# Masked gram logits: 42 groups by wide 128-lane loads from the first, a last stage of 10 triples in three loads, and W from the Activation queue

**Trace summary.** One profiled execution on the slowest core, in us unless ns is written; L12 is line 12 of the kernel. 1 busy time (PEld: TensorE's weight loads), 2 busy tenths in 40 slices (PEclk: granted clock), 3 DMA queues, 4 the chain that ended last, 5 costly groups with the idle time before them and its releaser, 6 DMA issues.

```text
span 184.0 us, 2568 instructions
## 1 busy us (share of the span) xinstructions
PE 165.1 (90%) x374; PEld 66.7 (36%) x374; DVE 129.2 (70%) x146; ACT 118.4 (64%) x763; POOL 51.5 (28%) x61
## 2 busy tenths in 40 slices
PE   7849999999999999999999999999999996506993
PEld 7213334433333333334333343433343332102453
DVE  0226877887788787878887888788788873601892
ACT  2055677877687687768867886887688674600581
POOL 3021322332224222422332242234224322100350
PEclk9999999999999999999999999999999998855897
DMA  3999999999999999999999999999999999990000
GB/s 85 212 291 290 290 291 291 290 290 291 291 288 291 290 292 286 292 292 289 289 290 289 290 292 290 289 289 292 291 290 288 292 202 163 174 147 7 0 0 2
DMA packets 28320, 44.62 MB, mean 242 GB/s; under 512 B 1307, under 2 KB 8347, under 8 KB 28315
## 3 DMA queue, kind: packets, MB, share of 16 engines
q1 hardware_dynamic: 28313, 44.57, 93.4%
q10 hardware_dynamic: 2, 0.00, 0.0%
HBM read 44.56 MB, written 0.01 MB: 242 GB/s over the span
## 4 chain that ended last, share of the span: by engine, by line
PE 47%; SPq 26%; DMA 23%; DVE 2%; issue 1%
PE psum L192 46%; SPq L118 23%; DMA x_ring<-in_r_x_dram 12%; DMA x_end<-in_r_x_dram 11%; SPq L135 2%; DVE products L254 1%; PE psum L239 1%; SPq L128 1%; SPq L124 1%; DVE logits L306 0%; DVE end_logits L308 0%
## 5 line engine op out<-in xcount | busy, mean ns | idle before, releaser
L192 PE MATMUL psum<-x_ring,weights 120*120 120x512 f32 x320 | 147.3, 610 | 6.5 <-DMA x_ring<-in_r_x_dram 6.3
L315 ACT ACTIVATE products<-products 120x128 f32<-120x128 f32 x360 | 105.9, 295 | 48.8 <-DVE products L254 48.8
L254 DVE TENSOR_TENSOR products<-psum,x_ring 120x1024 f32<-120x1024 f32 x80 | 98.0, 1225 | 38.6 <-PE psum L192 35.0
L192 PEld LDWEIGHTS psum<-x_ring,weights 120*120 120x120 f32 x320 | 55.6, 184 | 97.6 <-issue 52.3
L171 POOL TENSOR_TENSOR products<-products 120x448 f32<-120x448 f32 x40 | 45.4, 1136 | 113.7 <-DVE products L254 113.7
L315 ACT ACTIVATION_READ_ACCUMULATOR products<-products (+1 forms) x360 | 67.2, 187 | 0.0
L258 DVE TENSOR_REDUCE lane_sums<-products 120x448 f32 (+1 forms) x40 | 24.4, 609 | 0.0
L192 PE MATMUL psum<-x_end,weights 120*120 120x512 f32 (+1 forms) x22 | 11.6, 692 | 8.4 <-DMA x_end<-in_r_x_dram 8.4
L297 DVE TENSOR_TENSOR end_products<-psum,x_end 120x512 f32<-120x512 f32 (+1 forms) x11 | 7.5, 679 | 9.5 <-PE psum L192 9.5
L315 ACT ACTIVATE end_products<-end_products 120x128 f32<-120x128 f32 x21 | 6.3, 302 | 12.1 <-DVE end_products L297 12.1
L192 PEld LDWEIGHTS psum<-x_end,weights 120*120 120x120 f32 x22 | 4.7, 219 | 15.5 <-DMA x_end<-in_r_x_dram 9.2
(11 more groups left out here) (14 smaller groups left out, 2.4 us busy)
## 6 DMA issues: line engine op xcount, KB each, us to landing
x_end<-in_r_x_dram SPq DMA_DIRECT2D x1, 2520.0 KB, 21.9
x_ring<-in_r_x_dram SPq DMA_DIRECT2D x4, 240.0 KB, 4.6
x_ring<-in_r_x_dram SPq DMA_DIRECT2D x39, 0.5 KB, 10.6
w_blocks<-in_L_rec_W_dram SPq DMA_DIRECT2D x3, 18.8 KB
x_end<-in_r_x_dram SPq DMA_DIRECT2D x1, 40.0 KB, 19.9
out_dram<-logits SPq DMA_DIRECT2D x1, 7.5 KB
out_dram<-end_logits ACTq DMA_DIRECT2D x1, 0.0 KB
out_dram<-end_logits SPq DMA_DIRECT2D x1, 0.5 KB
```

Of the source, the lines that this page charges most:

```text
L192: return nc.tensor.matmul(into, weights[:, :], moving, start=True, stop=True)
L254: nc.vector.tensor_tensor(products[:, prod, a:b, :], y[:, half, a:b, :], x_ring[0:LANES, slot, a:b, :], ALU.mult).then_inc(multiplied, 1)
L315: last = nc.scalar.activation(prods[:, j, :], prods[:, j, :], ACT.Copy, accum_out=lane_sums[:, bass.ds(first_sum + j * apart, 1)])
```

**Timings so far.**

| | us |
|---|---|
| median of 3 runs (lowest, highest) | 185.56 (184.88, 185.61) |
| the profiled execution, its own time | 185.76 |
| span of the profile | 184.0 |
| TensorE busy (x374) | 165.1 (90%) |
| VectorE busy | 129.2 (70%) |
| ScalarE busy | 118.4 (64%) |
| GpSimd busy | 51.5 (28%) |
| DMA: 44.62 MB, mean | 242 GB/s |

**Computes.**

```python
# x: (2048, 40, 128) float32, W: (40, 40) float32
mask = jnp.triu(jnp.ones((F, F)), k=1)
gram = jnp.einsum('bfd,bgd->bfg', x, x)
logit = jnp.einsum('bfg,fg->b', gram, W * mask)
return logit[:, None]
```

**Modification.**

`FIRST` goes from 4 to 6, so that 42 groups and not 40 go through the ring, and 10 triples stay for the end, with the two batches over as the eleventh column. Group 0 is read by one load of 128 lanes like the others. The end is read by three loads (four, four and two triples), each with its own semaphore; the third piece waits for the two batches over as well. The three loads of W are issued from ScalarE's queue, ahead of its sums. The logits of the groups are written from 112 rows of six triples where it was 128 rows of five, and the small matmuls wait for VectorE's last group product where they waited for an end product.

```diff
-    FIRST = RING - 2
+    FIRST = RING
     ROUNDS = (TRIPLES // G - FIRST) // RING
     GROUPS = FIRST + ROUNDS * RING
     END = TRIPLES - GROUPS * G
...
-    ROWS = 128
+    ROWS = 112
     PER = BULK // ROWS
...
-        head_loaded = [sem(f"head_loaded_{i}") for i in range(len(HEADS))]
...
-        end_loaded = sem("end_loaded")
+        end_loaded = [sem(f"end_loaded_{i}") for i in range(len(ENDS))]
...
-            for k in range(K):
-                sp.dma_start(w_blocks[k * F:(k + 1) * F, :].rearrange("g (c f) -> g c f", c=K),
-                             w.rearrange("g (c f) -> g c f", c=1).broadcast_to([F, K, F])).then_inc(w_loaded, 16)
-
-            for i, (a, b) in enumerate(HEADS):
-                sp.dma_start(x_ring[0:LANES, 0, a:b, :], x_triples[:, bass.ds(2 * a, b - a, 2), :])\
-                  .then_inc(head_loaded[i], 16)
-            for s in range(1, RING):
-                load(s, s // 2, s % 2)
-            for g in range(RING, GROUPS):
-                sp.wait_ge(multiplied, (g - RING + 1) * STEPS)
+            for g in range(GROUPS):
+                if g >= RING:
+                    sp.wait_ge(multiplied, (g - RING + 1) * STEPS)
                 load(g % RING, g // 2, g % 2)
-            sp.dma_start(x_end[:, 0:END, :], x_triples[:, GROUPS * G:TRIPLES, :]).then_inc(end_loaded, 16)
+            for i, (a, b) in enumerate(ENDS):
+                b = min(b, END)
+                sp.dma_start(x_end[:, a:b, :], x_triples[:, GROUPS * G + a:GROUPS * G + b, :])\
+                  .then_inc(end_loaded[i], 16)
 
             sp.wait_ge(end_cleared, 1)
-            sp.dma_start(x_end[0:REST * F, END, :], x_rest).then_inc(end_loaded, 16)
+            sp.dma_start(x_end[0:REST * F, END, :], x_rest).then_inc(end_loaded[-1], 16)
...
             pe.wait_ge(weights_ready, 1)
-            for i, (a, b) in enumerate(HEADS):
-                pe.wait_ge(head_loaded[i], 16)
-                last = columns(y[:, 0, a:b, :], x_ring[0:LANES, 0, a:b, :])
-                if b % STEP == 0:
-                    last.then_inc(y_ready, 1)
-            for g in range(1, FIRST):
+            for g in range(FIRST):
                 pe.wait_ge(x_loaded[g], 16)
                 group(g % 2, g, (g - 2) * STEPS if g >= 2 else None)
             with pe.Fori(0, ROUNDS) as r:
                 for i in range(RING):
-                    slot = (FIRST + i) % RING
-
-                    pe.wait_ge(x_loaded[slot], r * 16 + (32 if 0 < slot < FIRST else 16))
-                    group((FIRST + i) % 2, slot, (r * RING + FIRST + i - 2) * STEPS)
-            pe.wait_ge(end_loaded, 32)
+                    pe.wait_ge(x_loaded[i], r * 16 + 32)
+                    group(i % 2, i, (r * RING + FIRST + i - 2) * STEPS)
             for i, (a, b) in enumerate(ENDS):
+                pe.wait_ge(end_loaded[i], 16 if b <= END else 32)
...
-            pe.wait_ge(end_multiplied, len(ENDS) - BANKS + 2)
+            pe.wait_ge(multiplied, GROUPS * STEPS)
...
+            for k in range(K):
+                act.dma_start(w_blocks[k * F:(k + 1) * F, :].rearrange("g (c f) -> g c f", c=K),
+                             w.rearrange("g (c f) -> g c f", c=1).broadcast_to([F, K, F])).then_inc(w_loaded, 16)
+
             for g in range(FIRST):
                 group_sums(g % PRODS, g, g // 2, g % 2)
```

**Forecast.** Transfers (3.62 us a load) and TensorE (3.65 us a group) were taken to run nearly level: 6.7 + 42 x 3.65 = 160.0, end pieces 162.6, span 168.0, time 169.7, plus 0.8: 170.5 us, range 168 to 175.

**Outcome.** The edit saved 7.3% of the run time.

| | before | after |
|---|---|---|
| median, us (lowest, highest; runs) | 185.31 (184.88, 185.61; 4) | 171.51 (171.39, 171.57; 4) |
| span of the profile, us | 184.0 | 169.7 |
| TensorE idle ahead of an `x_end` matmul | 8.4 | 0.0 |
| DMA, mean over the span | 242 GB/s | 264 GB/s |

The ratio is 0.9269, with a 95% interval of 0.924 to 0.9297: 13.8 us faster. The forecast was 170.5 in a range of 168 to 175.

What follows compares the result with a forecast made beforehand.

Steps and rivals of the forecast that it cites:

- the steady pace: Steady stretch: transfers at 290 GB/s, 3.62 us a 128-lane load; TensorE 3.65 us a group; neither changes.
- the two ends: Start and end of the kernel: group 1 lands 2.4 us earlier, at 10.3; three last pieces end at 162.6.
- Its term for the end: After the ring: 22 matmuls of 11.62 us, held back until 167.38, become three last pieces needing 2.6 us at full clock.
- The terms themselves: Whole kernel: ring done at 160.0, last pieces at 162.6, span 168.0, time 169.7 us before the added 0.8.
- the sum had 5.4: Behind TensorE's last matmul on x: 5.0 us to the span's end as before, plus 0.4 for two more summing matmuls.
- The 0.8 us: Allowance added to the total for a late W or a clock below full, 0.78 from 156 to 162 us before.
- a late W: Start: W shares the engines with the first wide load and may come up to 3 us later than at 3.4.
- The last group: End of the ring: 42 groups of 3.65 us from 6.7 end at 160.0 us.
- the landing of the first load: Start: first wide load issued at 0.8, landing at 1.2 + 1.9 + 3.6 = 6.7 us.
- The last bytes of the end: End loads: last 0.65 MB, at 151 to 190 GB/s, land 3.5 to 4.3 us behind group 41, at about 160.
- The 3.65 us a group: Steady stretch: TensorE's pace, from group 1 at 12.68 us to group 38 at 147.71.
- The worst case: Wide loads from the first, beside W, at 4.05 us each instead of 3.62: 187 us; slower given 0.01.

**Why the prediction was right.**

**The main cause.** The kernel before read its last 42 triples by a single load and waited for all of it. TensorE stood idle for 8.4 us, and only then did the 22 matmuls of these triples run, for 11.6 us, partly at half clock, with no transfer left to run beside them. The change leaves 10 triples for the end: their load is in before TensorE is done with the last ring group, the idle time is 0, and 6 matmuls of 2.52 us remain. TensorE is done with x 15.1 us earlier. With 42 groups alone, and nothing else of the change, the kernel took 173.39 us where the kernel before took 185.18. That it is the wait, more than the rate of the load, was shown on the kernel before: with its end read by eleven loads and eleven waits it took 171.44 us, with the same eleven loads and one wait for all 181.99. So of what that split gave, 10.5 us come from work that runs under the transfer, and 3.0 from faster transfers.

**The parts are not a sum.** Splitting the end load gave 13.7 us in the kernel before and nothing in the changed one (171.74 us with one end load, 171.51 with three). Moving 32 triples into wide loads gave 11.8 alone. Either one removes the same exposed tail.

**The total (170.5 against 171.51).** The forecast held the steady pace fixed and moved the two ends; that was right, since both kernels stream at 290 GB/s. Its term for the end, that 22 matmuls behind an idle wait become six without one, is what the traces show. Part of the closeness is luck. The terms themselves gave 169.7 us, 1.8 below the measured time: TensorE was done with the ring 1.4 us later than the sum had it, and the stretch behind TensorE's last matmul on x grew to 5.8 us where the sum had 5.4, since it left out the 1.03 us that the summing matmuls now wait for VectorE. The 0.8 us that brought the forecast to 170.5 were set aside for a late W or a low clock at the end, and neither showed at the end.

**The last group (160.0 us forecast for TensorE's end on it, 161.38 measured).** In the sum group 0 landed at 6.7 us and TensorE took 3.65 us for each of 42 groups from there. Two terms were mis-sized, the landing of the first load and that of the last. The first wide load landed 6.7 us after its issue at 0.87, at 7.6, where the sum had 5.9 us. From there to the last but one, at 153.1, the loads landed 3.64 us apart, but the last landed at 157.7, 4.7 us behind it: of the last four ring loads the median took 10.6 us from issue to landing and the last one 11.8. By then the end loads were running behind it, and from 155 us on the rate was 177 to 193 GB/s. The loads behind it are what delays it: when only the end load of the kernel before was split, its last ring load took 11.4 us in place of 12.8, and TensorE got that group at 151.79 us in place of 153.59. The time from issue to landing of the last four ring loads, in the kernel after, in the kernel before, and in the kernel before with the end load split:

```profile
DMA to landing us min/median/max: 10.2/10.6/11.8
DMA to landing us min/median/max: 10.4/10.7/12.8
DMA to landing us min/median/max: 10.4/10.7/11.4
```

The last bytes of the end landed at 159.9 us, as forecast (about 160). So the last ring load and the end loads shared the engines; what went to the one was missing from the other.

**TensorE's pace.** The 3.65 us a group that the forecast took for TensorE was the pace of the data. A group of eight matmuls takes 3.41 us at full clock, eight times the 0.427 that 22 of them took on average in 9.39 us. TensorE began at 8.30, after group 0 had landed at 7.6. Near the end it loads its weights for group 40 at 153.18, just behind the landing of that group's load at 153.1, although the row names VectorE as what ended the wait. So its late start had been made up for.

```profile
153.18 0.28 PEld L186 LDWEIGHTS psum<-x_ring,weights 120*120 120x120 f32 x2 [0.74 <-DVE products L241]
```

**The late W.** The forecast let W come up to 3 us later than at 3.4; it came at 7.9, 4.5 us later, just behind the first wide load, beside which it runs. The Trainium skill says in "DMA: Bandwidth & Descriptors", under "Issuing engines are not separate DMA queues", that transfers issued from different engines run on the same 16 DMA engines and interleave, and that a second issuing engine saves only issue time. The traces agree on both: W came only at 7.9 us, and the x loads were issued 1.4 us sooner (0.87 against 2.26). With W back on SyncE's queue, ready at 3.6 us, the kernel took 172.83 us, 1.3 more. The late W costs next to nothing, since the first wide load was in only at 7.6 and the end is set by the transfers.

**The clock.** The forecast put 0.8 us aside for a late W or a clock below full at the end. At the end the clock stayed at 1.00 until TensorE was done with x. The last idle time before that is 0.98 us, and the drop to 0.50 that the kernel before shows from 154.6 us on, behind its idle 2.18 us and again in its idle stretch, does not come. At the start TensorE worked at half pace until 13.4 us; that cost nothing, since the data set the pace later.

**The worst case** was wide loads at 4.05 us from the first. They kept 282 GB/s and more with W beside them, and 290 from 8 us on. What would have cost far more is the width: the same ring loads with 120 lanes take 5.06 us a group, and the kernel 236.72 us.

**What to carry to other kernels.**

Where the last stage of a streamed kernel waits for one large load, count twice: the idle time until it lands, and the work that then runs with nothing beside it. In this kernel either smaller loads with waits of their own or a smaller last stage removed both, and the second of them added nothing. At the start, put the first bulk load at the head of its queue and a small operand on another: if the stream sets the end and the compute engine is faster than the stream, a few microseconds of late start are made up for.

**What the hardware showed that was not expected.**

- **120 lanes against 128.** With the DRAM pattern unchanged, 128-lane loads moved in packets of 2 KB for the most part (24062 packets for 44.81 MB in all) at 290 GB/s, and 120-lane loads in packets of 512 bytes (83155 for 42.05 MB) at 180 to 194. Other numbers of lanes were not run. Reading eight unused lanes, 6.7% more bytes, made a group 3.6 us instead of 5.06. The Trainium skill, in "DMA: Bandwidth & Descriptors" under "Rules for kernel authors", gives 128 partitions and at least 1 MiB per DMA for the highest bandwidth. The trace agrees on the partitions: missing them by eight lanes cost a third of the rate.
- **Small loads were faster than one large one.** The same 42 triples of 120 lanes moved at 194 to 224 GB/s, over two kernels, as eleven loads of at most 240 KB, and at 164 to 179 as one load of 2520 KB. The same section of that page advises to coalesce many small transfers into a large one, above all under 64 KB; here, above that size, the measurement goes the other way. Why is open.
- **A half pace that the clock column does not show.** Weight loads of the first group stood 0.85 us apart until about 13 us and 0.43 after, while the clock column reads 1.00 for these stretches. The trace of the kernel after holds no clock record before 13.41 us, where its first one says 1.00, and the column reads 1.00 where no record stands. The idle 2.55 us ahead of the first group need not be the reason: the warm-up matmuls before them already ran at one pace to their end, 0.21 us apart, where those of the kernel before went over to 0.11 at its first clock record, at 4.45 us. So in the kernel after the clock seems not to have risen before 13.4 us. Where a record stands, the column agrees with the spacing: in the kernel before with its end in eleven loads and one wait for all, the clock reads 0.50 from 13 to 16 us and the weight loads are 0.85 us apart. The warm-up matmuls, after and before; the stretch of that run; and weight loads of the kernel after:

```profile
L200 PE MATMUL psum<-zeros 120*120 120x128 f32 x20 | 4.6, 428 | 1.1 <-DVE zeros L260 1.1
L206 PE MATMUL psum<-zeros 120*120 120x128 f32 x20 | 4.1, 389 | 1.1 <-DVE zeros L273 1.1
```

```profile
13.00:16.00 3.00, 3.00 (x5) 1.13 (x4) 0.35 (x1) 0.00 (x0) 0.00 (x0) 0.50 1.05 289
```

```profile
10.15 0.32 PEld L186 LDWEIGHTS psum<-x_ring,weights 120*120 120x120 f32 x1 [0.53 <-issue]
11.01 0.32 PEld L186 LDWEIGHTS psum<-x_ring,weights 120*120 120x120 f32 x1 [0.53 <-issue]
...
14.36 0.18 PEld L186 LDWEIGHTS psum<-x_ring,weights 120*120 120x120 f32 x1 [0.25 <-issue]
14.79 0.18 PEld L186 LDWEIGHTS psum<-x_ring,weights 120*120 120x120 f32 x1 [0.25 <-issue]
```
